# Two layer norms of one tick share an addition, a power and a shift

### What does this kernel compute?

```python
x = x + _L0_gnn_ref(_layernorm(x, axis=-1), adj, w_src, w_dst, attn_b)
x = x + _L0_ffn_ref(_layernorm(x, axis=-1), Wg, bg, W1, b1, W2, b2)

def _layernorm(x, axis=-1, eps=1e-05):
    m = jnp.mean(x, axis=axis, keepdims=True)
    v = jnp.var(x, axis=axis, keepdims=True)
    return (x - m) / jnp.sqrt(v + eps)
```

### What does the change do?

The statistics, variances, rstd and shifts of the two norms now lie side by side in tiles of four columns: the first norm of graph k in columns 0 and 1, the second norm of graph k-6 in columns 2 and 3. One variance addition for both runs on VectorE near the end of tick k, one power on GpSimd as the first step of its tick k, and one shift on VectorE near the start of tick k+1. The normalising instructions on ScalarE read their half of the columns.

```diff
+        mv = [sb(f"mv_{i}", [P, 2 * RB, 2], F32) for i in range(2)]
+        var = [sb(f"var_{i}", [P, 2 * RB], F32) for i in range(2)]
+        rstd = [sb(f"rstd_{i}", [P, 2 * RB], F32) for i in range(2)]
+        shift = [sb(f"shift_{i}", [P, 2 * RB], F32) for i in range(2)]
...
+        def norm_cols(k):
+
+            lo = 0 if k.within(GRAPHS) else RB
+            hi = 2 * RB if k.past(6) else RB
+            return slice(lo, hi)
+
+        def norm_slot_read(eng, k):
+
+            if k.past(2) and k.back(2).within(GRAPHS):
+                eng.wait_ge(nf_ready, 2 * (k.i - 1))
+            if k.past(8):
+                eng.wait_ge(xn_ready, 2 * (k.i - 7))
...
-            def root1(g):
-
-                if g.within(GRAPHS):
-                    pool.wait_ge(stats1_steps, 4 * (g.i + 1))
-                    if g.past(1):
-                        pool.wait_ge(root1_steps, 2 * g.i)
+            def root(k):
+
+                if k.within(NORMS):
+                    c = norm_cols(k)
+                    pool.wait_ge(var_ready, k.i + 1)
+                    norm_slot_read(pool, k)
                     settle(pool, "pool")
-                    nc.gpsimd.tensor_tensor(var1[:, :], mv1[g.slot(2)][:, :, 1], eps[:, :], ALU.add)\
-                        .then_inc(root1_steps, 1)
-                    pool.wait_ge(root1_steps, 2 * g.i + 1)
-                    if g.past(2):
-                        pool.wait_ge(nf_ready, 2 * (g.i - 1))
-                    settle(pool, "pool")
-                    nc.gpsimd.tensor_tensor(rstd1[g.slot(2)][:, :], var1[:, :], minus_half[:, :], ALU.pow)\
-                        .then_inc(root1_steps, 1)
-
-            def root2(g):
-
-                if g.within(GRAPHS):
-                    pool.wait_ge(stats2_steps, 4 * (g.i + 1))
-                    if g.past(1):
-                        pool.wait_ge(root2_steps, 2 * g.i)
-                    settle(pool, "pool")
-                    nc.gpsimd.tensor_tensor(var2[:, :], mv2[g.slot(2)][:, :, 1], eps[:, :], ALU.add)\
-                        .then_inc(root2_steps, 1)
-                    pool.wait_ge(root2_steps, 2 * g.i + 1)
-                    if g.past(2):
-                        pool.wait_ge(xn_ready, 2 * (g.i - 1))
-                    settle(pool, "pool")
-                    nc.gpsimd.tensor_tensor(rstd2[g.slot(2)][:, :], var2[:, :], minus_half[:, :], ALU.pow)\
-                        .then_inc(root2_steps, 1)
+                    nc.gpsimd.tensor_tensor(rstd[k.slot(2)][:, c], var[k.slot(2)][:, c], minus_half[:, c], ALU.pow)\
+                        .then_inc(root_ready, 1)
...
             def tick(k):
+                root(k)
                 scatter(k.back(14))
-                root1(k)
                 free(k.back(15))
-                root2(k.back(6))
             pool.sem_inc(rows_free, 8)
             ticks(pool, tick)
...
-                    sc.wait_ge(shift2_ready, g.i + 1)
+                    sc.wait_ge(shift_ready, g.i + 7)
                     sc.wait_ge(rows_free, g.i + 1)
                     p = g.slot(2)
                     for r in range(RB):
                         nc_act(rowbuf[:, RB * g.slot(8) + r, 0:H], x2[g.slot(4)][:, r, :], ACT.Identity,
-                               bias=shift2[p][:, r:r + 1], scale=rstd2[p][:, r:r + 1]).then_inc(xn_ready, 1)
+                               bias=shift[p][:, RB + r:RB + r + 1], scale=rstd[p][:, RB + r:RB + r + 1]).then_inc(xn_ready, 1)
...
+            def variances(k):
+
+                if k.within(NORMS):
+                    c = norm_cols(k)
+                    if k.within(GRAPHS):
+                        dve.wait_ge(stats1_steps, 4 * (k.i + 1))
+                    if k.past(6):
+                        dve.wait_ge(stats2_steps, 4 * (k.i - 5))
+                    if k.past(2):
+                        dve.wait_ge(root_ready, k.i - 1)
+                    v.tensor_scalar(var[k.slot(2)][:, c], mv[k.slot(2)][:, c, 1], EPS, None, ALU.add)\
+                        .then_inc(var_ready, 1)
+
+            def shifts(k):
+
+                if k.within(NORMS):
+                    c, p = norm_cols(k), k.slot(2)
+                    dve.wait_ge(root_ready, k.i + 1)
+                    norm_slot_read(dve, k)
+                    v.scalar_tensor_tensor(out=shift[p][:, c], in0=mv[p][:, c, 0], scalar=-1.0, in1=rstd[p][:, c],
+                                           op0=ALU.mult, op1=ALU.mult).then_inc(shift_ready, 1)
...
                 second_norm, sum_up_x2 = stats2(k.back(6)), residual(k.back(6))
                 go_on(peak)
                 go_on(sum_up_x2)
-                shifts1(k.back(1))
+                if k.past(1):
+                    shifts(k.back(1))
                 go_on(sum_up_x2)
                 copy_logits(k.back(9))
                 go_on(peak)
                 go_on(choice)
-                shifts2(k.back(7))
                 go_on(peak)
                 go_on(choice)
                 go_on(first_norm)
@@ -988,6 +974,7 @@
                 go_on(choice)
                 go_on(second_norm)
                 go_on(choice)
+                variances(k)
                 go_on(choice)
                 mask(k.back(1))
                 go_on(choice)
```

More of the change, by code:

```diff
@@ L150, in build_gat_moe @@
         ones = sb("ones", [P, P], F32)
-        eps = sb("eps", [P, RB], F32)
-        minus_half = sb("minus_half", [P, RB], F32)
+        minus_half = sb("minus_half", [P, 2 * RB], F32)
         ones_bf = sb("ones_bf", [P, P], BF16)
@@ L252, in build_gat_moe @@
         stats2_steps = sem("stats2_steps")
[L253 to L256, removed]
+        var_ready = sem("var_ready")
+        root_ready = sem("root_ready")
+        shift_ready = sem("shift_ready")
         nf_ready = sem("nf_ready")
@@ L312, in build_gat_moe @@
         assert STEP_SPLITS[-1][-1] == 2 * E - 1
-        CONSTS = 23
+        CONSTS = 22
+        NORMS = GRAPHS + 6
         CHOOSE = 13
@@ L457, in _ @@
             const(nc.gpsimd.memset(ones[:, :], 1.0))
-            const(nc.gpsimd.memset(eps[:, :], EPS))
             const(nc.gpsimd.memset(minus_half[:, :], -0.5))
@@ L592, in normalise @@
                 if g.within(GRAPHS):
-                    sc.wait_ge(shift1_ready, g.i + 1)
+                    sc.wait_ge(shift_ready, g.i + 1)
                     if g.past(4):
@@ L598, in normalise @@
                         nc_act(nf[g.slot(4)][:, r, 0:H], xb[g.slot(8)][:, r, :], ACT.Identity,
-                               bias=shift1[p][:, r:r + 1], scale=rstd1[p][:, r:r + 1]).then_inc(nf_ready, 1)
+                               bias=shift[p][:, r:r + 1], scale=rstd[p][:, r:r + 1]).then_inc(nf_ready, 1)
             def copy_nfT(g):
@@ L740, in stats1 @@
                     if g.past(2):
-                        dve.wait_ge(shift1_ready, g.i - 1)
+                        dve.wait_ge(shift_ready, g.i - 1)
                     settle(dve, "dve")
                     for r in range(RB):
-                        v.bn_aggr(mv1[g.slot(2)][:, r, :], stat1[:, r, :]).then_inc(stats1_steps, 1)
+                        v.bn_aggr(mv[g.slot(2)][:, r, :], stat1[:, r, :]).then_inc(stats1_steps, 1)
             def stats2(g):
@@ L755, in stats2 @@
                     dve.wait_ge(stats2_steps, 4 * g.i + 2)
-                    if g.past(2):
-                        dve.wait_ge(shift2_ready, g.i - 1)
+                    dve.wait_ge(shift_ready, g.i + 5)
                     settle(dve, "dve")
                     for r in range(RB):
[L760 to L779, removed]
+                        v.bn_aggr(mv[g.slot(2)][:, RB + r, :], stat2[:, r, :]).then_inc(stats2_steps, 1)
```

### What did one profiled run look like?

How to read it: one execution, slowest core, us unless ns; L and a number is a source line. 1 busy time by engine, 2 the same in 40 slices (tenths; PEclk the granted TensorE clock), 3 DMA queues, 4 the chain that set the end, 5 groups by cost and what they waited for, 6 DMA issues and landing times.

```text
span 1132.2 us, 31901 instructions
## 1 busy us (share of the span) xinstructions
PE 1016.0 (90%) x8541; PEld 886.8 (78%) x8542; DVE 677.9 (60%) x1827; ACT 529.7 (47%) x1162; POOL 453.6 (40%) x496
## 2 busy tenths in 40 slices
PE   4999989983069899999999999999999999999993
PEld 3687777773058688888888888888888888888883
DVE  4798878875458675645555454555545555454651
ACT  3676767663145563444434444443444434343441
POOL 3336777777702323333333333333333323233332
PEclk9899999995579899999999999999999999999997
DMA  5535545435744542333323323332333333232222
GB/s 189 162 113 166 177 161 182 160 125 171 239 150 124 153 114 44 51 51 45 51 44 51 48 46 51 46 51 43 51 48 46 51 46 51 43 51 44 50 43 28
DMA packets 86628, 100.76 MB, mean 89 GB/s; under 512 B 8688, under 2 KB 80304, under 8 KB 86448
## 3 DMA queue, kind: packets, MB, share of 16 engines
q1 hardware_dynamic: 59984, 64.49, 19.1%
q0 software_dynamic: 26592, 35.67, 18.6%
HBM read 53.56 MB, written 46.57 MB: 88 GB/s over the span
## 4 chain that ended last, share of the span: by engine, by line
PE 68%; POOL 11%; issue 9%; DMA 4%; DVE 4%; ACT 2%; SPq 1%; POOLq 1%; ACTq 0%; DVEq 0%
PE o_ps L1270 31%; PE bank L1250 29%; POOL expert_rows L532 9%; DMA out_dram<-yout,place_tok 3%; PE bank L1230 3%; PE o_ps L1130 1%; PE bank L1144 1%; DMA xr<-expert_rows 1%; PE bank L1156 1%; PE bank L1190 1%; DMA W<-in_x_dram 1%; ACT act L683 1%; POOL var L514 0%; DVE row_region L1061 0%; POOL rstd L520 0%
## 5 line engine op out<-in xcount | busy, mean ns | idle before, releaser
L1250 PE MATMUL bank<-xTh,W 128*128 128x256 f16 x2272 | 387.1, 274 | 4.6 <-DVE xTl L1049 4.4
L1270 PE MATMUL o_ps<-W,row_region 128*128 x3408 | 385.4, 273 | 2.2 <-DVE row_region L1063 1.1
L560 POOL DMA_INDIRECT out_dram<-yout,place_tok x142 | 232.1, 1635 | 380.1 <-DMA out_dram<-yout,place_tok 217.9
L1270 PEld LDWEIGHTS o_ps<-W,row_region 128*128 128x128 f16 x3408 | 331.7, 98 | 44.6 <-issue 3.7
L1250 PE MATMUL bank<-xTl,W 128*128 128x256 f16 x1136 | 311.3, 274 | 0.0
L683 ACT ACTIVATE act<-bank,b1T 128x256 f32<-128x256 f32 x568 | 233.9, 470 | 83.4 <-DVE row_region L1063 39.3
L1250 PEld LDWEIGHTS bank<-xTh,W 128*128 x2272 | 223.5, 98 | 32.4 <-issue 5.5
L695 ACT ACTIVATE yout<-ysum,place_w 128x256 f32<-128x256 f32 x142 | 64.4, 500 | 359.7 <-DVE ysum L1073 354.5
L1061 DVE CAST row_region<-act 128x512 f16<-128x512 f32 x284 | 121.4, 427 | 150.9 <-ACT act L683 145.6
L1063 DVE TENSOR_TENSOR row_region<-act,row_region 128x512 f16<-128x512 f32 x284 | 196.7, 693 | 9.8
L1073 DVE SCALAR_TENSOR_TENSOR ysum<-o_ps,b_sb 128x512 f32<-128x512 f32 x71 | 49.1, 692 | 176.8 <-PE o_ps L1270 176.3
(11 more groups left out here) (135 smaller groups left out, 893.9 us busy)
## 6 DMA issues: line engine op xcount, KB each, us to landing
xr<-expert_rows SPq DMA_DIRECT2D x71, 260.0 KB, 2.7
stage<-in_L_ffn_W_dram SPq DMA_DIRECT2D x16, 1024.0 KB, 5.8
W<-in_x_dram SPq DMA_DIRECT2D x32, 256.0 KB, 3.0
W<-in_adj_dram SPq DMA_DIRECT2D x32, 256.0 KB, 4.2
out_dram<-W SPq DMA_DIRECT2D x16, 256.0 KB, 3.2
out_dram<-x SPq DMA_DIRECT2D x16, 256.0 KB, 3.3
expert_rows<-template SPq DMA_DIRECT2D x9, 260.0 KB, 2.7
out_dram<-yout,place_tok POOLq DMA_INDIRECT x142, 3.8
```

Of the source, the lines that this page charges most:

```text
L560: nc.gpsimd.indirect_dma_start(out, bass.IndirectOffsetOnAxis(ap=place_tok[v.slot(2)][:, s:s + 1], axis=0), yout[v.slot(2)][:, s, :], None ...
L1250: ins = mm(h_ps[j][:, f % 2, :], W[:, bass.ds(e * (4 * HALF) + at, P)], xT[t.slot(2)][:, k, :], start=(n == 0), stop=(n == 5))
L1270: ins = mm(y_ps[t.slot(2)][:, s, :], src[:, f, s * P:(s + 1) * P], W[:, bass.ds(e * (4 * HALF) + at, H)], start=(n == 0), stop=(n == 3 * F ...
```

### How long did it take before?

| What | Value |
|---|---|
| Times of the three runs | 1136.29, 1137.07, 1139.74 us; median 1137.07 us |
| Span of the profiled execution (no time of its own is listed beside the three) | 1132.2 us |
| Mean granted TensorE clock over the span | 0.949 of full speed |
| PE (TensorE matmuls) busy over the span | 1016.0 us, 90% |
| DVE (VectorE) busy over the span | 677.9 us, 60% |
| ACT (ScalarE) busy over the span | 529.7 us, 47% |
| POOL (GpSimd) busy over the span | 453.6 us, 40% |
| Chain that ended last: GpSimd's scatter, L532 | 9% of the span |
| Busy from 129 to 158 us (29 us): PE, DVE, ACT, POOL | 27.34, 25.07, 19.61, 23.10 us |

### What was predicted before the run?

GpSimd's pace of 7.5 us a tick was to give way to a loop through all engines of 11.5 us: 4.0 us more in some 18 ticks, plus 70 us, giving 1207 us (range 1185 to 1226 us).

### What happened to the run time?

Change in run time: +0.6%.

The changed kernel takes 1143.91 us (median of 4 runs, 1142.43 to 1145.44) against 1136.92 us (4 runs, 1136.29 to 1139.74): a ratio of 1.006, 95% interval 1.0038 to 1.0081. It is slower by 7.0 us, where 70 us were forecast.

What follows compares the result with a forecast made beforehand.

Steps and rivals of the forecast that it cites:

- That the kernel gets slower: Whole kernel: slower than before, by 70 us, with a chance of 0.90.
- The loop of 11.5 us for a tick of 7.5: Ticks 15 to 32: variance addition, power, scatters, free, normalise2, copy, addition into ad, second aggregate; 4.0 us more per tick.
- the sum: Times of one round through all engines, variance addition to second aggregate's end, added up to 11.5 us.
- the handoff: Between GpSimd's scatters (4.9 us) and ScalarE's normalise2: 0.3 us.
- GpSimd sets the pace in ticks 15 to 31: From about 99 to 228 us of the kernel before, GpSimd determines the tick of about 7.5 us.
- the saving of 1 us a tick: GpSimd's lighter tick saves about 1 us in each of 17 ticks if normalise2 finds its row freed early enough.
- the other side of the forecast: Ticks 15 to 31: the loop does not bind and the kernel ends at 1120 us; chance of faster 0.07.
- What leaves GpSimd: GpSimd's tick: two additions and one power are removed, about 1.1 us plus pauses.
- A lower granted clock in looser ticks: In the lengthened ticks a lower clock could add a little; no size was given.
- The expert stage untouched: The expert stage, after the ticks, was to stay as it was, with no time added.

Runs made afterwards that it cites:

- scatters of the next graph: The changed kernel with GpSimd's tick issuing scatter(k-13) instead of scatter(k-14), still behind the power and ahead of free(k-15): 1149.86 us.

### Why the prediction missed the size

The main cause of the 7.0 us is the order of GpSimd's tick. The merged power, which waits for VectorE's late variance addition, was made its first step, and the four scatters and free were put behind it. With the scatters alone put back ahead of the power the changed kernel took 1133.5 us instead of 1143.9. The kernel before, reordered in the same way and with nothing merged, took 1150.5 us, 13.5 us above before. The merging itself is no loss: it gains 3.4 us in the old order and 6.5 us in the new one.

In what follows, free is GpSimd's release of a place in the row buffer, which it gives once a graph's scatters have landed, and normalise2 is ScalarE's second normalisation, which waits for that place. VectorE's addition into ad, once a tick, serves as the mark of a tick.

- That the kernel gets slower, by a new order in which normalise2 waits behind GpSimd's power and scatters: right in direction. The power alone does not hold normalise2 up: with free straight behind the power and the scatters ahead of both (1133.5 us) normalise2 never waited for free from 110 to 230 us. With only free moved from there to behind the next scatters, which themselves have to wait in every fourth tick, the time was 1149.9 us.
- The loop of 11.5 us for a tick of 7.5: this is the step that failed. It counted all four scatters, 4.9 us, between the power and free. In the changed kernel normalise2 starts 0.86 us after the first scatter starts, with three of the four not begun. That term measures 0.9 us where the sum had 5.2 with the handoff; the power was put too low, at 0.7 us, and takes 1.18. The loop measures 7.26 us, and the ticks 7.90 instead of 7.58 us, so 17 of them give 5.4 us and not 70. The trace of before already had the sign: normalise2 started at 135.23 us, released by free, while the power ahead of free in the program ran from 135.13 to 135.85 us. And four scatters stood ahead of free in the kernel before too, which the prediction's account of it left out. A release in the program behind an instruction is not a release at its end.
- The lag of the scatters was not in the sum. It needs no longer tick: each scatter goes out 4.7 us later against VectorE's ticks (from 1.43 us ahead of the addition into ad to 3.31 us behind it), the run of scatters from tick 32 on takes 83.3 us before and 83.5 us in the changed kernel (83.4 to 84.8 us in three of the other kernels, 86.4 us with the scatters of the next graph, 95.7 us with free ahead of the scatters), and the expert stage begins when it is over. It is nearly as large as what the longer ticks cost.
- GpSimd sets the pace in ticks 15 to 31: only in part. In the kernel before, the chain that ended last does run along it (from 120 to 240 us its scatters are 39.9% of the chain). With the scatters first, GpSimd's busy time from 110 to 230 us is 83.2 us instead of 94.6, and the ticks are 7.51 instead of 7.58 us. VectorE's list, with its wait for TensorE's node_scores, is as long. So the saving of 1 us a tick, on which the other side of the forecast rested, was not to be had either; the kernel with the scatters first gained 3.4 us.
- What leaves GpSimd, about 1.1 us a tick: nearer to 0.6. Before, two additions and two powers took 0.21, 0.72, 0.18 and 0.69 us, 1.80 together; the merged power over four columns takes 1.18 us.
- A lower granted clock in looser ticks: there, and not in the sum. From 110 to 230 us it is 0.92 against 0.95 before. What it costs is part of the 5.4 us.
- The expert stage untouched: right. From the last scatter's start to the end of the span it is 820.9 us before and 819.7 us after.

Three things stay open. Which part of the 5.4 us in the ticks is the wait for free, and which the lower clock: with copy and matmul order changed so that its path was cut, the ticks were 7.81 us and not back at 7.5, but that order added waits of its own. What the lag alone costs: its 4.7 us are read from the two traces, and no run changed the lag and nothing else. And the time at which GpSimd lets free pass its scatters was seen (0.7 to 1.4 us after the first one's start, once 2.2) but not varied.

### What carries over to other kernels?

Merging small operations of two pipelines ties the earlier one to the later one's data, and the merged step must then stand somewhere in each engine's list. Look at what stands behind it there. Work that was ready long ago should be issued ahead of the wait (10.4 us here). A release for which others wait should not stand behind work that may have to wait itself (16.4 us), and it should be for transfers old enough to have landed (28.6 us, with some lag in it). And look at the lag between engines as well as at the length of a tick, since a stage that ends in a fixed run of one engine's work passes the lag on in full.

### What did the runs show of the hardware?

- A semaphore release on GpSimd passed three queued scatters: 0.86 us from the first one's start to the released instruction, 3.0 us before the fourth one's start.
- A wait for a landing on GpSimd held up the scatters behind it: 2.54 us of idle time between the power and the next scatter, in the kernel with free ahead of the scatters.
- GpSimd's power over 128 partitions took 0.69 to 1.01 us for 2 columns in the kernel before, and 1.01 to 1.36 us for 4 in the changed one.
- One program, two starts. In the changed kernel's profile, and in two others of the merged kernels, node_scores of ticks 3 to 5 took 1.86 to 1.87 us, where those of ticks 3 and 4 took 1.05 before. The profile's granted clock reads 1.00 there from 14 to 42 us, which the matmuls do not bear out: in the kernel before, node_scores at 32.5 us took the same 1.87 us at a granted clock of 0.50. The addition into ad of tick 12 came at 82.06 us in the changed kernel. In three others whose work up to tick 12 is the same it came at 77.31 us (scatters of the next graph), 79.26 (free ahead of the scatters) and 81.73 (scatters first), and before at 78.90. So up to 4.8 us of a profiled start differ from execution to execution, and the 2.5 us by which the changed kernel's profiled execution is late at tick 15 are not put down to the change.
